# A kernel of gated cross-attention and a routed feed-forward layer: another split of the centring between GpSimd and VectorE, and new instruction orders on all engines

## The chip, the cores and the metric

The kernel runs on one core of a Trainium2 chip. The metric is the device time of one execution in microseconds; the median of several runs is given. The engines are called PE (TensorE), DVE (VectorE), ACT (ScalarE), POOL (GpSimd) and SP (SyncE, which here only issues DMAs).

## The reference

x is (2, 512, 1024), ctx is (2, 1024, 1024), both float32. Cut to what matters:

```python
q1 = fake_quant(layernorm(x), s1, z1)      # round to 0..255, back to (q - z) * s
q2 = fake_quant(ctx, s2, z2)
x = x + tanh(g_xattn) * matmul(q1, q2)
h = layernorm(x)
routing = softmax(h[:, 179:-1].mean(1) @ router_W.T + router_b)
base = h @ W.T + b
lora = sum over 8 experts of routing * (h @ A_e.T) @ B_e.T * 2
x = x + tanh(g_ffn) * (base + lora)
```

## The kernel before, in words

x is cut into eight tiles of 128 rows: tiles 0 to 3 are batch 0, 4 to 7 batch 1. The context of each batch is cut into eight row blocks of 128; blocks 0 to 7 are batch 0's. Each batch passes through two stages.

**Attention.** ACT rounds a context block to 8 bits (`quantise_ctx`, L564), and somebody subtracts 128 and makes fp16 of it (`centre_ctx`): for batch 0 POOL for the blocks in `BY_POOL` (L484) and DVE for the others (L769), for batch 1 ACT. For a tile of x, DVE takes the layer norm's statistics (`ln1_stats`, L724 to L741), POOL the reciprocal root (`ln1_rsqrt`, L474), DVE rounds to 8 bits (`quantise_x`, L764), ACT makes fp16 rows (`centre_x`, L557). The rows must be transposed: tiles 0 to 2 by PE (`transpose_xq`, L1152), tiles 3 to 7 by DMA (`transpose_rows`, L326), as `XQ_BY_DMA` says. PE then multiplies, for tiles 0 and 1 block by block as they come (`attend_step`, L1179), for the others in halves of four blocks (`attend_half(t, n, part)`, L1191; n is the half of the columns). The zero point's part comes from the sums of the context's columns (`column_sum_step`, L1204). `warm_up` (L1159) multiplies constants and has no result. DVE adds both into x (`attention_out` L810, `correct_x` L800).

**Feed-forward.** Second layer norm; the normalised rows are split in a high and a low part of a 4-byte format, and so is the weight, which arrives in 12 pieces: 0 to 7 are W (512 KB each), 8 and 9 are A, 10 and 11 are B (256 KB each). ACT makes the high part (`piece_high`, L578), POOL the low part (`piece_low`, L497). PE multiplies high by high, high by low and low by high: `base_term(t, n, term, h)` (L1264) does one of the three for four row blocks, `base` (L1232 to L1234) all three. Tiles 0 and 1 of batch 0 are normalised by ACT (`normalised`, L584) and transposed by PE (`transpose_xhat`, L1227); the other tiles are transposed by DMA in a high and a low part (`transpose_high`, `transpose_low`, L334 and L342), and copied by ACT (`high_back`) and DVE (`low_back`). `lora_down` and `lora_up` are the two products with A and B, the router's weights come in between (`router`, `softmax`, `route_column`, `routed_t`). ACT adds a constant for each row (`add_row_constant`), POOL the bias (`add_bias`, L504), DVE the accumulated product (`final`, L933), and SP stores.

Three pairs of PSUM banks hold what PE accumulates. Which tile uses which pair is fixed (`attend_acc`, `base_acc`), and PE waits for the last reader of a bank. No scheduler runs: for each engine the order of its steps is written out by hand as a list of calls, and each step waits on counters for what it needs. An engine does its steps strictly in the order of its list. All large DMAs go through SP's queue, in the order of SP's list: x, the context, and the weight pieces, then DMA transposes, batch 1's context and the stores. A piece of W lands where a quantised context block lay, so it waits for ACT:

```python
def load_piece(i):
    if i < W_PIECES:
        sp.wait_ge(ctx_u8_ready, 2 * (i % W_HALF) + 2)
def transpose_rows(t):
    sp.wait_ge(xq_rows_ready, 2 * (t + 1))
```

Of the kernel before, what the change touches and what calls it, by code (L numbers as in the profile page):

```python
# [21 lines left out]
def gated_block(nc, x, ctx, scalars, w_t, a_t, b_t, bias, router_t, router_b, out):  # L22
# [29 lines left out]
    with ExitStack() as stack:  # L52
# [192 lines left out]
        BY_POOL = (1, 3, 5)  # L245
# [66 lines left out]
        def _(sp):  # L312
# [54 lines left out]
            def load_bias():  # L367
                sp.dma_start(gbias[:, :], bias.broadcast_to([P, O])).then_inc(bias_in, 16)
# [69 lines left out]
            store(3, 0)  # L438
            transpose_high(5)
            transpose_low(5)  # L440
            transpose_high(6)
            transpose_low(6)
            transpose_high(7)
            transpose_low(7)
            store(3, 1)
# [13 lines left out]
        def _(pool):  # L459
# [27 lines left out]
            def sum_early(c):  # L487

                wait_centred(pool, c)
                if c >= 2:  # L490
                    pool.wait_ge(early_sums, c - 1)
                nc.gpsimd.tensor_tensor(ctx_colsum[:, :], ctx_q[:, 0, :] if c == 1 else ctx_colsum[:, :],
                                        ctx_q[:, c, :], ALU.add).then_inc(early_sums, 1)

# [15 lines left out]
            centre_ctx(1)  # L510
            centre_ctx(3)
            ln1_rsqrt(2)
            centre_ctx(5)
# [7 lines left out]
            piece_low(4)  # L521
            piece_low(5)
            ln2_rsqrt(2)
            piece_low(6)
            ln1_rsqrt(4)
            piece_low(7)
            ln2_rsqrt(3)
            add_bias(0)
            piece_low(8)
            piece_low(9)  # L530
            add_bias(1)
            piece_low(10)
            piece_low(11)
            ln1_rsqrt(5)
            add_bias(2)
            ln1_rsqrt(6)
            add_bias(3)
            ln1_rsqrt(7)
            ln2_rsqrt(4)
            ln2_rsqrt(5)  # L540
            ln2_rsqrt(6)
            ln2_rsqrt(7)
            add_bias(4)
# [6 lines left out]
        def _(act):  # L550
# [121 lines left out]
            high_rows(2)  # L672
            piece_high(8)
            high_back(2)
            add_row_constant(0)
            piece_high(9)
            piece_high(10)
            add_row_constant(1)
            high_rows(3)
            scaled_bias()  # L680
# [3 lines left out]
            add_row_constant(2)  # L684
            centre_ctx(8)
            quantise_ctx(9)
            quantise_ctx(10)
            router_exp(0)
            centre_ctx(9)
            quantise_ctx(11)  # L690
            centre_ctx(10)
            quantise_ctx(12)
            centre_ctx(11)
            centre_ctx(12)
            quantise_ctx(13)
# [3 lines left out]
            quantise_ctx(15)  # L699
            centre_x(5)  # L700
            centre_ctx(14)
            centre_ctx(15)
            centre_x(6)
            add_row_constant(3)
            centre_x(7)
            high_rows(4)
            high_back(4)
            high_rows(5)
            high_back(5)
            high_rows(6)  # L710
            high_back(6)
            high_rows(7)
            high_back(7)
            add_row_constant(4)
            add_row_constant(5)
            add_row_constant(6)
            router_exp(1)
# [4 lines left out]
        def _(dve):  # L722
# [49 lines left out]
            def sum_ctx(c):  # L772

                k = c - K
                wait_centred(dve, c)
                if k >= 2:
                    dve.wait_ge(colsum_done, k - 1)
                nc.vector.tensor_tensor(ctx_colsum[:, :], ctx_q[:, 0, :] if k == 1 else ctx_colsum[:, :],
                                        ctx_q[:, k, :], ALU.add).then_inc(colsum_done, 1)

# [182 lines left out]

            ln1_stats(0, 0)
            ln1_stats(0, 1)
            gains()
# [3 lines left out]
            ln1_stats(1, 0)  # L970
            ln1_stats(1, 1)
            transposed_xq(0, 0)
            transposed_xq(0, 1)
            centre_ctx(0)
            ln1_coef(1)
            ln1_stats(2, 0)
            quantise_x(1)
            centre_ctx(2)
            ln1_stats(2, 1)
# [12 lines left out]
            transposed_xq(2)  # L992
            correct_x(0, 0)
            attention_out(0, 1)
            ln2_stats(0, 0)
            correct_x(0, 1)
            attention_out(1, 0)
            ln2_stats(0, 1)
            attention_out(1, 1)
            ln2_coef(0)  # L1000
            correct_x(1, 0)
# [500 lines left out]
```

## Time and profile before

| | us |
|---|---|
| median of 3 runs | 166.42 (166.0 to 166.62) |
| the profiled execution | 165.99 |
| its span | 164.0 |
| PE busy | 154.4 |
| DVE, ACT, POOL busy | 120.8, 77.3, 59.9 |

The profile is of one execution, and all its times are from the start of its span. A busy PE means that a matmul was in flight: neighbours overlap, so the pace is read from start to start and not from the duration of one. A row with xN merges N instructions. In brackets is the time for which the engine sat idle ahead of a row and what ended it. The duration of a DMA row of SP's queue is the time to issue it; the transfer comes later.

### The profile page before, as it was taken

To read this page: it belongs to the slowest core of one execution; us is meant where nothing else is said; L and a number is where in the kernel's file an instruction comes from. 1 tells how busy PE (TensorE), PEld (TensorE's weight loads), DVE (VectorE), ACT (ScalarE), POOL (GpSimd) and SP (SyncE) were. 2 spreads that over 40 slices of the span, in tenths; PEclk is the share of its full clock that TensorE was granted. 3 is DMA by queue.
4 is the path that set the end of the run, shared out by engine and by line. 5 is a ranking of instruction groups with operands and counts; after the bars stand their busy time and mean duration, and the time that the engine had idled before them with its cause. 6 is when DMAs were issued, how large, how long until landed. Compare 5 with 4: busy or idle time off the path is not lost.

```text
span 164.0 us, 2217 instructions
## 1 busy us (share of the span) xinstructions
PE 154.4 (94%) x724; PEld 110.5 (67%) x724; DVE 120.8 (74%) x222; ACT 77.3 (47%) x89; POOL 59.9 (37%) x51
## 2 busy tenths in 40 slices
PE   0989998899999999999999999999999999999991
PEld 0334453488888887778886544688888878788880
DVE  0889989998798899947997699998946942454012
ACT  3387897557619499695980032520351903000000
POOL 3133447979583699610015011101010597100000
PEclk9999999999999999999999999999999999999998
DMA  3999999999155697451692037690093500023411
GB/s 101 387 418 413 397 388 166 334 383 359 58 71 152 156 268 258 151 230 71 193 144 46 0 37 210 191 205 0 0 132 68 128 0 0 0 81 136 170 64 64
DMA packets 28861, 27.18 MB, mean 166 GB/s; under 512 B 20018, under 2 KB 21298, under 8 KB 28850
## 3 DMA queue, kind: packets, MB, share of 16 engines
q1 hardware_dynamic: 28706, 27.04, 55.9%
q8 instruction: 6, 0.10, 0.3%
q14 instruction: 5, 0.04, 0.1%
q10 hardware_dynamic: 144, 0.00, 0.0%
HBM read 18.39 MB, written 4.19 MB: 138 GB/s over the span
## 4 chain that ended last, share of the span: by engine, by line
PE 80%; DMA 11%; SPq 4%; ACT 2%; issue 1%; DVE 1%; DVEq 0%; ACTq 0%
PE tr L1264 13%; PE acc L1264 13%; PE acc L1191 9%; PE acc L1232 8%; PE acc L1233 8%; PE acc L1234 8%; DMA w_land<-ctx 8%; PE tr L1233 3%; PE tr L1232 3%; PE tr L1234 3%; DMA xq_t<-raw 3%; PE t_ps L1232 2%; PE t_ps L1233 2%; PE t_ps L1234 2%; PE tr L1191 2%; SPq L356 2%
## 5 line engine op out<-in xcount | busy, mean ns | idle before, releaser
L504 POOL TENSOR_TENSOR x_sb<-x_sb,gbias 128x1024 f32<-128x1024 f32 x8 | 19.6, 2458 | 28.7 <-ACT x_sb L621 24.6
L724 DVE BATCH_NORM_STATS2 stats<-x_sb 128x6 f32<-128x512 f32 x32 | 21.5, 683 | 0.6 <-DMA x_sb<-x 0.4
L497 POOL TENSOR_TENSOR w_lo<-w_land,w_hi 128x1024 fp32r<-128x1024 f32 x8 | 20.0, 2513 | 2.2 <-ACT w_hi L578 2.2
L1191 PE MATMUL acc<-ctx_q,xq_t 128*128 128x512 f16 x80 | 18.8, 380 | 1.0 <-DMA xq_t<-raw 1.0
L1232 PE MATMUL acc<-w_hi,xt_hi 128*128 128x512 f32 x48 | 19.0, 396 | 0.0
L1233 PE MATMUL acc<-w_lo,xt_hi 128*128 128x512 f32 x48 | 18.7, 390 | 0.0
L1234 PE MATMUL acc<-w_hi,xt_lo 128*128 128x512 f32 x48 | 18.7, 389 | 0.0
L479 POOL TENSOR_TENSOR rstd<-var_eps,neg_half 128x1 f32<-128x1 f32 x8 | 5.0, 619 | 31.5 <-DVE var_eps L821 31.5
L615 ACT ACTIVATE xt_hi<-raw 128x1024 fp32r<-128x1024 f16 x6 | 6.4, 1062 | 18.8 <-DMA raw<-raw 15.3
L557 ACT ACTIVATE raw<-xq_u,mid_neg 128x1024 f16<-128x1024 uint8 (+1 forms) x9 | 9.4, 1047 | 11.3 <-issue 9.4
L1191 PEld LDWEIGHTS acc<-ctx_q,xq_t 128*128 128x128 f16 x80 | 7.4, 98 | 10.6 <-DMA xq_t<-raw 1.5
L608 ACT ACTIVATE raw<-x_sb,ln_bias,rstd 128x1024 f16<-128x1024 f32 x6 | 7.4, 1236 | 10.0 <-DVE ln_bias L826 10.0
L564 ACT ACTIVATE early_u<-w_land,par,inv_s 128x1024 uint8<-128x1024 f32 x8 | 9.8, 1235 | 4.5 <-DMA w_land<-ctx 4.4
L1159 PE MATMUL acc<-ones 128*128 128x512 f16 x22 | 7.6, 510 | 4.3 <-DMA x_sb<-x 4.3
L933 DVE SCALAR_TENSOR_TENSOR x_sb<-acc,th,x_sb 128x512 f32<-128x512 f32 x10 | 7.3, 748 | 5.1 <-PE acc L1234 5.1
L810 DVE SCALAR_TENSOR_TENSOR x_sb<-acc,gain,x_sb 128x512 f32<-128x512 f32 x14 | 10.4, 744 | 0.0
L564 ACT ACTIVATE ctx_u<-raw,par,inv_s 128x1024 uint8<-128x1024 f32 x8 | 9.7, 1230 | 1.4 <-DMA raw<-ctx 1.4
L1232 PEld LDWEIGHTS acc<-w_hi,xt_hi 128*128 128x128 f32 x48 | 9.0, 188 | 2.0
L1234 PEld LDWEIGHTS acc<-w_hi,xt_lo 128*128 128x128 f32 x48 | 9.0, 188 | 1.9
L851 DVE CAST xt_lo<-raw 128x1024 fp32r<-128x1024 f16 x6 | 7.7, 1288 | 3.5 <-DMA raw<-raw 2.9
L1233 PEld LDWEIGHTS acc<-w_lo,xt_hi 128*128 128x128 f32 x48 | 9.0, 188 | 1.8
L474 POOL TENSOR_TENSOR rstd<-var_eps,neg_half 128x1 f32<-128x1 f32 x8 | 5.7, 708 | 12.1 <-DVE var_eps L741 12.0
(123 smaller groups left out, 343.3 us busy)
## 6 DMA issues: line engine op xcount, KB each, us to landing
w_land<-ctx SPq DMA_DIRECT2D x8, 512.0 KB, 9.0
w_land<-w_t SPq DMA_DIRECT2D x8, 512.0 KB, 7.8
raw<-ctx SPq DMA_DIRECT2D x8, 512.0 KB, 4.1
out<-x_sb SPq DMA_DIRECT2D x15, 256.0 KB, 2.4
x_sb<-x SPq DMA_DIRECT2D x7, 512.0 KB, 8.1
x_sb<-x SPq DMA_DIRECT2D x2, 256.0 KB, 3.8
a_land<-a_t SPq DMA_DIRECT2D x2, 256.0 KB, 8.4
gbias<-bias SPq DMA_DIRECT2D x1, 512.0 KB, 10.6
```

The lines of the kernel that those rows point to most:

```text
L497: nc.gpsimd.tensor_tensor(pieces[i][2], piece_raw(i), pieces[i][1].bitcast(F32), ALU.subtract).then_inc(w_lo_done, 1)
L504: nc.gpsimd.tensor_tensor(x_sb[:, t % XS, :], x_sb[:, t % XS, :], gbias[:, :], ALU.add).then_inc(xb_ready, 1)
L557: nc.scalar.activation(xq_rows(t)[:, cols], xq_u8[:, cols], ACT.Identity, bias=mid_neg[:, :], accum_out=total).then_inc(xq_rows_ready, parts)
L564: nc.scalar.activation(ctx_8bit(c), ctx_raw(c), ACT.Identity, bias=par[:, Z2:Z2 + 1], scale=inv_s[:, 1:2]).then_inc(ctx_u8_ready, 1)
L724: return nc.vector.bn_stats(stats[:, i, h, :], x_sb[:, t % XS, h * 512:(h + 1) * 512])
L810: nc.vector.scalar_tensor_tensor(out=sl, in0=attend_acc(t)[n][:, :], scalar=gain[:, 0:1], in1=sl, op0=ALU.mult, op1=ALU.add).then_inc(x1_d ...
L851: nc.vector.tensor_copy(xt_lo[:, t % TB, :, :], by_block(xhat_rows(t)[3])).then_inc(xt_lo_ready, NH)
L1191: mm = nc.tensor.matmul(attend_acc(t)[n][:, :], xq_t[:, t % TB, k, :], ctx_q[:, k, n * 512:(n + 1) * 512], start=(k == 0), stop=(k == K - 1))
L1232: nc.tensor.matmul(dst, lhs_hi, rhs_hi, start=first, stop=False)
L1233: nc.tensor.matmul(dst, lhs_hi, rhs_lo, start=False, stop=False)
L1234: return nc.tensor.matmul(dst, lhs_lo, rhs_hi, start=False, stop=last)
L1264: nc.tensor.matmul(base_acc(t)[n][:, :], lhs[:, t % TB, k, :], rhs[:, k, n * 512:(n + 1) * 512], start=(term == "hi_hi" and k == 0), stop= ...
```

## The change

`BY_POOL` becomes (0, 2, 4), and the lists of calls of all five engines are permuted. No step is added or removed. POOL's unused helper `sum_early` moves to DVE. PE's list from tile 3's attention to tile 0's first base term is as before, at the same place behind the same steps. Cut to its core:

```diff
-        BY_POOL = (1, 3, 5)
+        BY_POOL = (0, 2, 4)
...
             load_x_half(0)
             load_x_half(1)
+            load_x(1)
             load_ctx(0)
-            load_x(1)
+            load_x(2)
             load_ctx(1)
             load_ctx(2)
-            load_x(2)
             load_ctx(3)
+            load_x(3)
             load_ctx(4)
-            load_x(3)
             load_ctx(5)
+            load_piece(9)
             load_ctx(6)
             load_ctx(7)
             load_piece(0)
...
             load_piece(2)
             load_piece(3)
+            load_piece(8)
             transpose_rows(3)
             load_piece(5)
-            load_piece(9)
+            load_piece(11)
+            load_bias()
+            load_piece(10)
+            load_piece(6)
             load_piece(7)
-            load_piece(6)
+            load_router()
             load_x(4)
-            load_piece(8)
-            load_bias()
-            load_x(5)
-            load_piece(10)
-            load_piece(11)
-            load_router()
             load_x(6)
             transpose_high(2)
             transpose_low(2)
+            load_x(5)
...
             store(0, 0)
             store(0, 1)
+            transpose_rows(4)
             load_x(7)
-            transpose_rows(4)
             transpose_rows(5)
-            transpose_rows(6)
-            transpose_rows(7)
             store(1, 0)
-            transpose_high(4)
             store(1, 1)
             store(2, 0)
             store(2, 1)
+            transpose_rows(6)
+            transpose_rows(7)
+            transpose_high(4)
             transpose_low(4)
...
             ln1_rsqrt(0)
             ln1_rsqrt(1)
-            centre_ctx(1)
-            centre_ctx(3)
+            centre_ctx(0)
             ln1_rsqrt(2)
-            centre_ctx(5)
+            centre_ctx(2)
+            centre_ctx(4)
             ln1_rsqrt(3)
...
             quantise_ctx(4)
+            centre_x(2)
             quantise_ctx(5)
             quantise_ctx(6)
             quantise_ctx(7)
-            centre_x(2)
             piece_high(0)
             centre_x(3)
...
             piece_high(5)
+            scaled_bias()
             piece_high(6)
-            piece_high(7)
             normalised(1, 0)
             normalised(1, 1)
+            piece_high(7)
             xt_high(1, 0)
...
             centre_x(7)
             high_rows(4)
+            add_row_constant(3)
             high_back(4)
...
             transposed_xq(0, 0)
+            ln1_coef(1)
+            ln1_stats(2, 1)
+            quantise_x(1)
             transposed_xq(0, 1)
-            centre_ctx(0)
...
+            centre_ctx(1)
+            row_constant(0)
+            ln1_coef(2)
             ln1_stats(3, 0)
+            quantise_x(2)
+            centre_ctx(3)
             transposed_xq(1)
-            ln1_coef(2)
-            centre_ctx(4)
-            quantise_x(2)
             ln1_stats(3, 1)
+            centre_ctx(5)
+            ln1_coef(3)
             centre_ctx(6)
-            row_constant(0)
+            quantise_x(3)
             centre_ctx(7)
-            ln1_coef(3)
-            quantise_x(3)
+            transposed_xq(2)
+            row_constant(1)
             attention_out(0, 0)
-            transposed_xq(2)
             correct_x(0, 0)
...
             transpose_xq(0, 0)
             transpose_xq(0, 1)
+            attend_step(0, 0)
+            column_sum_step(0)
             warm_up(4)
-            column_sum_step(0)
+            attend_step(0, 1)
             column_sum_step(1)
-            attend_step(0, 0)
-            attend_step(0, 1)
+            warm_up(2)
             column_sum_step(2)
+            transpose_xq(1)
             attend_step(0, 2)
-            warm_up(2)
-            transpose_xq(1)
             column_sum_step(3)
             attend_step(0, 3)
             attend_step(1, 0)
             attend_step(1, 1)
             attend_step(1, 2)
+            attend_step(0, 4)
+            column_sum_step(4)
+            transpose_xq(2)
+            column_sum_step(5)
             attend_step(1, 3)
-            attend_step(0, 4)
-            attend_step(1, 4)
-            column_sum_step(4)
+            column_sum_step(6)
             attend_step(0, 5)
-            column_sum_step(5)
-            attend_step(1, 5)
             attend_step(0, 6)
             attend_step(0, 7)
-            transpose_xq(2)
-            column_sum_step(6)
             column_sum_step(7)
+            attend_step(1, 4)
+            attend_step(1, 5)
             attend_step(1, 6)
+            attend_half(2, 0, 0)
             attend_step(1, 7)
-            attend_half(2, 0, 0)
             attend_half(2, 0, 1)
...
             base_term(0, 0, "lo_hi", 0)
+            base_term(0, 1, "hi_hi", 0)
             base_term(0, 0, "hi_lo", 1)
-            base_term(0, 1, "hi_hi", 0)
+            transpose_xhat(1, 0)
             base_term(0, 1, "lo_hi", 0)
-            base_term(0, 1, "hi_hi", 1)
-            transpose_xhat(1, 0)
             transpose_xhat(1, 1)
...
             lora_up(0, 0)
             lora_up(0, 1)
             lora_up(1, 0)
+            base(3, 0, 0, halfk)
             lora_up(1, 1)
-            base(3, 0, 0, halfk)
-            base(3, 1, 0, halfk)
+            base(3, 0, halfk, K)
+            base_term(2, 0, "hi_lo", 1)
             lora_up(2, 0)
+            attend_half(4, 0, 0)
+            attend_half(4, 0, 1)
             lora_up(2, 1)
-            base(3, 0, halfk, K)
-            attend_half(4, 0, 0)
             column_sums()
-            attend_half(4, 0, 1)
-            base(3, 1, halfk, K)
             attend_half(4, 1, 0)
             lora_up(3, 0)
+            attend_half(5, 0, 0)
             attend_half(4, 1, 1)
-            attend_half(5, 0, 0)
             attend_half(5, 0, 1)
-            lora_up(3, 1)
-            attend_half(6, 0, 0)
+            base(3, 1, 0, halfk)
+            base(3, 1, halfk, K)
             attend_half(5, 1, 0)
             attend_half(5, 1, 1)
-            attend_half(6, 0, 1)
-            attend_half(6, 1, 0)
-            attend_half(6, 1, 1)
             attend_half(7, 0, 0)
+            lora_up(3, 1)
             attend_half(7, 0, 1)
             attend_half(7, 1, 0)
             attend_half(7, 1, 1)
...
             lora_up(6, 1)
+            base(7, 1, 0, halfk)
             base(7, 0, halfk, K)
-            base(7, 1, 0, halfk)
             lora_up(7, 0)
             base(7, 1, halfk, K)
             lora_up(7, 1)
```

## Rows read from the trace of the kernel before

**Rows 1.** The page: busy time by engine, and the granted clock in its 40 slices.
```profile
PE 154.4 (94%) x724; PEld 110.5 (67%) x724; DVE 120.8 (74%) x222; ACT 77.3 (47%) x89; POOL 59.9 (37%) x51
...
PEclk9999999999999999999999999999999999999998
```

**Rows 2.** Stretches: us, busy of PE, PEld, DVE, ACT, POOL, granted clock, DMA share, GB/s.
```profile
29.20:160.60 131.40, 131.37 (x614) 100.50 (x614) 96.61 (x167) 56.45 (x65) 47.27 (x29) 1.00 0.49 133
160.60:164.00 3.40, 0.03 (x1) 0.00 (x0) 0.87 (x2) 0.00 (x0) 0.00 (x0) 0.82 0.23 77
```

**Rows 3.** The chain that ended last, 7 to 30 us: start, us, what.
```profile
7.09 12.45 DMA w_land<-ctx
...
24.25 4.94 DMA xq_t<-raw
```

**Rows 4.** PE's timeline: start, us, instruction, count, idle before.
```profile
29.23 2.77 PE L1191 MATMUL acc<-ctx_q,xq_t 128*128 128x512 f16 x12 [0.99 <-DMA xq_t<-raw]
...
40.86 1.03 PE L1227 MATMUL tr<-ident,xhat 128*128 128x128 f32 x8
...
98.71 6.21 PE L1191 MATMUL acc<-ctx_q,xq_t 128*128 128x512 f16 x28
...
106.60 1.07 PE L1264 MATMUL tr<-w_lo,xt_hi 128*128 128x512 f32 x4
107.51 1.07 PE L1264 MATMUL tr<-w_hi,xt_hi 128*128 128x512 f32 x4
```

**Rows 5.** SP's timeline, x tile 4 and piece 8; then their landings.
```profile
28.29 0.52 SPq L320 DMA_DIRECT2D x_sb<-x  x1
28.86 0.43 SPq L361 DMA_DIRECT2D a_land<-a_t  x1
...
DMA to landing us min/median/max: 9.5/9.5/9.5
...
DMA to landing us min/median/max: 9.8/9.8/9.8
```

**Rows 6.** Timeline 10 to 14 us: POOL's centring of a block, and DVE's.
```profile
10.80 1.04 POOL L484 TENSOR_SCALAR ctx_q<-early_u 128x1024 f16<-128x1024 uint8 x1
11.23 1.17 DVE L769 TENSOR_SCALAR ctx_q<-early_u 128x1024 f16<-128x1024 uint8 x1
...
13.75 0.68 DVE L769 TENSOR_SCALAR ctx_q<-early_u 128x1024 f16<-128x1024 uint8 x1
```

**Rows 7.** SP's timeline, 79 us; landings of tiles 4's and 5's transposes; two stretches.
```profile
79.06 0.34 SPq L320 DMA_DIRECT2D x_sb<-x  x1
79.50 18.68 SPq L326 DMA_TRANSPOSE xq_t<-raw  x4
...
DMA to landing us min/median/max: 4.8/4.8/4.8
...
DMA to landing us min/median/max: 3.8/3.8/3.8
...
26.00:27.00 1.00, 1.00 (x6) 0.41 (x5) 1.00 (x3) 0.12 (x1) 1.00 (x1) 1.00 1.53 48
...
81.00:82.00 1.00, 1.00 (x6) 0.82 (x5) 1.00 (x3) 1.00 (x3) 0.00 (x0) 1.00 0.92 340
```

**Rows 8.** Landing of piece 5; issue and landing of pieces 7 and 6; ACT's timeline.
```profile
DMA to landing us min/median/max: 5.0/5.0/5.0
...
L361 SPq DMA_DIRECT2D w_land<-w_t x2: 468/486/505, 27.2 to 27.8; - x2
...
DMA to landing us min/median/max: 7.9/8.3/8.7
...
36.49 2.01 ACT L578 ACTIVATE w_hi<-w_land 128x1024 fp32r<-128x1024 f32 x2 [1.17 <-DMA w_land<-w_t]
38.40 1.50 ACT L584 ACTIVATE xhat<-x_sb,ln_bias,rstd 128x512 f32<-128x512 f32 x2
```

**Rows 9.** PE's timeline, the warm-up matmuls at the start.
```profile
4.29 6.01 PE L1159 MATMUL acc<-ones 128*128 128x512 f16 x16 [4.29 <-DMA x_sb<-x]
```

More of the change, by code:

```diff
@@ L672, in _ @@
             high_rows(2)
+            high_back(2)
+            high_rows(3)
+            add_row_constant(0)
+            add_row_constant(1)
             piece_high(8)
-            high_back(2)
-            add_row_constant(0)
             piece_high(9)
             piece_high(10)
-            add_row_constant(1)
-            high_rows(3)
-            scaled_bias()
+            add_row_constant(2)
             high_back(3)
@@ L699, in _ @@
             quantise_ctx(15)
+            centre_ctx(14)
             centre_x(5)
-            centre_ctx(14)
             centre_ctx(15)
             centre_x(6)
-            add_row_constant(3)
             centre_x(7)
             high_rows(4)
+            add_row_constant(3)
             high_back(4)
@@ L709, in _ @@
             high_back(5)
+            add_row_constant(4)
             high_rows(6)
+            high_rows(7)
             high_back(6)
-            high_rows(7)
             high_back(7)
-            add_row_constant(4)
+            router_exp(1)
             add_row_constant(5)
             add_row_constant(6)
-            router_exp(1)
             add_row_constant(7)
@@ L779, in sum_ctx, with sum_early @@
                                         ctx_q[:, k, :], ALU.add).then_inc(colsum_done, 1)
+            def sum_early(c):
+                wait_centred(dve, c)
+                if c >= 2:
+                    dve.wait_ge(early_sums, c - 1)
+                nc.vector.tensor_tensor(ctx_colsum[:, :], ctx_q[:, 0, :] if c == 1 else ctx_colsum[:, :],
+                                        ctx_q[:, c, :], ALU.add).then_inc(early_sums, 1)
             def row_constant(t):
@@ L962, in _ @@
                                     ALU.mult).then_inc(gsteps, 1)
+            gains()
             ln1_stats(0, 0)
             ln1_stats(0, 1)
-            gains()
+            ln1_stats(1, 0)
             ln1_coef(0)
@@ L1080, in _ @@
             ln2_stats(4, 1)
+            correct_x(5, 0)
             attention_out(5, 0)
-            final(3, 1)
             ln2_coef(4)
+            ln2_norm(4)
+            low_rows(4)
+            ln2_stats(5, 0)
             correct_x(5, 1)
@@ L1431, in _ @@
             attend_half(7, 1, 1)
+            base_term(4, 0, "hi_hi", 0)
+            attend_half(6, 0, 0)
+            attend_half(6, 0, 1)
+            base_term(4, 0, "hi_lo", 0)
+            base_term(4, 0, "hi_hi", 1)
+            attend_half(6, 1, 0)
+            attend_half(6, 1, 1)
             base_term(4, 1, "hi_hi", 0)
-            base_term(4, 0, "hi_hi", 0)
+            base_term(4, 0, "hi_lo", 1)
+            base_term(4, 1, "hi_hi", 1)
             base_term(4, 1, "hi_lo", 0)
-            base_term(4, 0, "hi_hi", 1)
-            base_term(4, 0, "hi_lo", 0)
-            base_term(4, 1, "hi_hi", 1)
+            base_term(4, 1, "lo_hi", 1)
             base_term(4, 1, "hi_lo", 1)
+            base(5, 0, 0, halfk)
             base_term(4, 0, "lo_hi", 0)
-            base_term(4, 0, "hi_lo", 1)
+            base(5, 0, halfk, K)
             base_term(4, 0, "lo_hi", 1)
-            base_term(4, 1, "lo_hi", 1)
-            base(5, 0, 0, halfk)
-            base(5, 0, halfk, K)
             base(5, 1, 0, halfk)
+            base(5, 1, halfk, K)
+            base(6, 1, 0, halfk)
             base_term(4, 1, "lo_hi", 0)
-            base(5, 1, halfk, K)
             base(6, 0, 0, halfk)
-            base(6, 1, 0, halfk)
-            base(6, 0, halfk, K)
-            router(1)
-            lora_down(1, 0, halfk)
-            lora_down(1, halfk, K)
-            route_column(1)
-            base(6, 1, halfk, K)
+            lora_down(1, 0, halfk)
+            router(1)
+            lora_down(1, halfk, K)
+            base(6, 1, halfk, K)
+            route_column(1)
+            base(6, 0, halfk, K)
             lora_up(4, 0)
@@ L1458, in _ @@
             lora_up(5, 0)
+            lora_up(5, 1)
             base(7, 0, 0, halfk)
-            lora_up(5, 1)
             lora_up(6, 0)
             lora_up(6, 1)
+            base(7, 1, 0, halfk)
             base(7, 0, halfk, K)
-            base(7, 1, 0, halfk)
             lora_up(7, 0)
```

196 lines of the change are left out of this document (90 added, 106 removed).

## The prediction

> **What bounds the kernel now.** I read the page first, for which engine is full: TensorE (PE) is busy for 154.4 of 164.0 us and no other engine comes near it [rows 1]. The windows say where PE is not full: from 29.20 to 160.60 us it is busy for all but 0.03 us, and its matmuls are the same before and after the change; the 3.4 us behind 160.6 are the last output pieces [rows 2], and what is left of its 9.6 idle us lies ahead of 29.2. So the end moves by what moves the point from which PE never stops again, plus any new hole. The chain of waits shows that point [rows 3]: the last block of the context (row block 7), ScalarE's and VectorE's quantising of tiles 2 and 3, the DMA transpose of tile 3's rows (issued 24.25, landed 29.2), and PE. The PE timeline shows the hole: 0.99 us put down to that transpose [rows 4]. That 0.99 us is also nearly all that can be won.
>
> **How far PE itself gets.** The loads stand in one full queue: context block 7, issued at 7.09, lands 12.45 us later, at 19.5 [rows 3]. The change puts piece 9 (256 KB) ahead of it and of block 6. What 256 KB cost is read between x tile 4, issued 28.29 and landed 9.5 later (37.8), and piece 8, issued 28.86 and landed 9.8 later (38.7): 0.85 us [rows 5]. Block 7 then lands at 20.4. The swaps ahead of it (x1 before block 0, x2 before block 1, x3 before block 4) exchange equal loads of 512 KB, some 1.3 us each: x tiles come 1.3 to 2.6 us earlier, blocks 0, 1, 2 and 4 come 1.3 later (1.4 lie between the landings of pieces 7 and 6, 27.2+7.9 and 27.8+8.7 [rows 8]). The first attention step waits for GpSimd: block 0 is quantised by 9.3, the second reciprocal root done about when it was (POOL was free of it at 10.80), centring 1.04 [rows 6], so 11.9; before, the first attention matmul started at 13.3. GpSimd's centring of blocks 0, 2 and 4 thus costs the end nothing: its cover is the arrival of block 7, and VectorE centres that one in both versions. Were that cover gone, 1.04 instead of 0.68 a block [rows 6] would cost 0.36 each.
>
> For block 7: quantise 1.24 after landing, behind block 6's, to 21.8 (before: 20.8); VectorE then does quantise_x(3) and the centring, to 22.7 (before: 21.5). Behind it PE has 28 matmuls (attention 0 step 7, its column sum, attention 1 steps 4 to 7, tile 2's 16). 28 such fp16 matmuls in a row took 6.21 with the end of the last [rows 4]. PE comes to tile 3's attention at 28.8, 0.6 later than the 28.24 at which its wait began (29.23-0.99 [rows 4]). Tile 3 stands in the same place of PE's order as before; "later" can only come from its data.
>
> **Tile 3's transpose.** Its rows are ready at 24.1 in both versions (quantise_x(3) ends at 22.0; ScalarE turns it to fp16 by 24.1). On the queue it now finds piece 9's 0.85 us and piece 8's 0.85 us more ahead. Before, its data moved from about 25.3, when piece 3's were done; now not before 27.0. How long it takes from there is not fixed. One end: the same 3.9 us as before, which lands it at 30.9. The other: tile 4's transpose, issued at 79.50 behind a 512 KB load issued 0.44 earlier; that load's bytes moved until 82.0, at 340 GB/s in the last slice, and the transpose landed 4.8 after issue, at 84.3, so 2.3 behind the load's bytes; its follower, tile 5's, with no load ahead took 3.8 from issue [rows 7]. This gives 29.4. Both include loads that come behind or beside. I expect the upper part, since pieces 5, 11 and the bias follow at once, as pieces 5 and 7 did in the slower case. PE goes on at 29.4 to 30.9 instead of 29.23.
>
> The page "DMA: Bandwidth & Descriptors" of the Trainium skill, section "Queues, rings and completion order", has descriptors consumed in ring order on each DMA engine. It speaks against this change: by it the transpose stands behind both pieces, and the sum would be the 1.7 us of the upper end. The delay of tile 4's transpose [rows 7] agrees; no row shows the order on one DMA engine.
>
> **A second place that gives the same.** Tile 1's normalised rows are made by ScalarE behind piece_high(6). Piece 6, issued at 27.8, landed 8.7 later, at 36.5, and ScalarE had waited 1.17 us for the pair [rows 8]. The queue now has piece 8, piece 11, the bias and piece 10 ahead of piece 6 and piece 7 no longer: 256+256+512+256-512 = 768 KB net, 2.1 us by 1.4 per 512 KB, so 38.6. ScalarE: 1.05 for the piece, 0.75 for half a tile [rows 8]: PE can transpose tile 1 from 40.4. PE did so at 40.86, having eight base terms behind tile 0's transpose; now six, so two fours of matmuls, 1.81 us [rows 4], come later. Without delay it would stand there at 40.86-1.81 = 39.05; from 40.4 on it is 1.35 late. These two do not add: whoever is late at tile 3 is not late again here. Even with tile 3's rows at 29.4, this wait lifts the shift to 1.3. It needs piece 6's lateness to be repeated: from piece 5 (issued 25.6, landed 5.0 later, at 30.6) to piece 7 (35.1) there are 4.5 us for piece 9 and piece 7 [rows 8], which by the prices above are 2.3. These 2.2 us are bound to no bytes; without them the wait is gone.
>
> **The rest of the orders.** PE's matmuls are only permuted. I went through the waits with the durations of the rows. Closest: base(3, 0) starts 2.1 us after lora_up(0, 0) did, and needs its final, 0.75 of VectorE: free. Tile 4's attention, now before lora_up(2, 1) and base(3, 1): its rows no longer have load_x(7) ahead, so about 3.8 from issue, and stand 1.5 us before need. Tile 7's attention now comes before tile 6's: quantise_x(7), ScalarE 1.2, 3.8 for the transpose, some 1.0 before need. add_row_constant(3) is moved behind high_rows(4), so add_bias(3) of 2.4 us on GpSimd ends some 3 us before tile 6's bank must be free. In batch 1's base terms VectorE's work (layer norm, low rows) ends 3 to 5 us ahead. SP passes stores and transposes by each other: stores (1, 0) to (2, 1) now stand ahead of tile 6's and 7's transposes, their finals are done by then, and 1.2 us of issue each is in the margins. query and router steps lie 2 us or more ahead. All at zero; the cover is that PE has 0.7 to 5 us of other matmuls in front of each, and each would cost its lateness if it went. The six late warm-up matmuls (1.3 us) only fill holes ahead of 20 us. The tail keeps its last three steps and 3.4 us [rows 2]: zero.
>
> **Sum.** PE's unbroken stretch starts late by 0.2 to 1.7 us through tile 3, and by 1.3 in effect through piece 6: I take 1.4. The profiled run took 165.99 (span 164.0 and 2.0 around it), which would be 167.4; the median of the runs is 0.43 above it, 166.42, so I say 167.8. One per cent is 1.7 us; about 0.5% (0.83 us) is what a measurement of this kernel can tell from no change.
>
> **Rivals.**
> (a) The transpose overlaps the pieces and piece 6 comes without its straggling part. Then tile 3's rows land by 29.2, 5 us after issue as now, PE stands ready at 28.8, and the time is 165.7 to 166.7, likeliest 166.2, so on the other side by 0.2: the hole of 0.99 shrinks by PE's 0.4. It decides where the landing is below 29.2. For it: the DMA moved only 48 GB/s in the slice from 26 to 27 us [rows 7], so the transpose is not all transfer. Against: tile 4's delay. With halfway cases (landing below 30.0, piece 6 by 37.5) 0.36.
> (b) PE's hole, now 1.9 instead of 0.99 us and in a stretch with several smaller ones, makes the clock fall. Price: the sixteen warm-up matmuls at the start took 6.01 us [rows 9], where sixteen at the pace of the 28 above take 3.6, so 2.4 more, most of them at the lower of the two levels (1.2 instead of 2.4 GHz). 167.8+2.4 = 170.2. The granted clock is at full in all slices of the page but the last [rows 1], through the hole of 0.99 us too (the slice of the first matmuls also reads full, so this row is not sharp). Chance 0.05. "TensorE: Matmul & The Clock Gate" of the Trainium skill, section "HAM oscillation", says that waiting for DMA between matmuls can put the clock back to half; no wait in this trace shows it.
> (c) One of the free margins isn't: tile 7's rows or a VectorE step that waits on GpSimd's use of SBUF (the widest such row: a centring of 0.68 us that took 1.17 [rows 6]) costs PE 0.5 to 1.2 us more: 168.3 to 169.0. Chance 0.14.
> (d) As forecast, 0.40. The rest of 0.05 would be shorter than 165.6: block 7 and tile 3's rows both early, for which no row speaks; PE's 28 matmuls behind block 7 allow 0.9 us at most.
> Slower by over 0.5% holds (b), (c) and most of (d): 0.58. Within 0.5%: 0.36. Faster: 0.06. The range for 8 in 10 leaves out (b), the rest, and of (a) the low end: 166.0 to 169.2.
>
> **What would show it.** Right: block 7 landing at about 20.4, the wait of PE for xq_t at 1 to 2.2 us, its end near 30 to 31; or PE waiting for tile 1's normalised rows at 40; PE full from there on; last matmul near 162. Wrong: tile 3's rows landed by 29.3 and no wait at 39 to 40; a hole behind 45 us; a granted clock below full between 25 and 45; a tail longer than 3.4.

## The result, and the profile after

The changed kernel took 168.48 us (median of 4 runs, 167.93 to 168.68), the kernel before 166.52 (4 runs, 166.0 to 166.88): a ratio of 1.0108, 95% interval 1.0068 to 1.0147, slower by 1.1 to 2.4 us (the bare medians differ by 1.96 us, 1.2%). The profiled execution took 168.52 us with a span of 166.5; that of before 165.99 and 164.0, so the pair of traces has to explain 2.5 us. The traced execution of the kernel before was the fastest of its four, 0.5 us below their median, and that of the changed kernel was near its own median: the pair shows some 0.5 us more than the medians do.

The page first, as in [rows 1]: the same 724 matmuls and the same busy time of TensorE, at the full clock in every slice. No engine works longer; the 2.5 us are idle time of TensorE.

```profile
PE 154.5 (93%) x724; PEld 110.4 (66%) x724; DVE 121.9 (73%) x222; ACT 77.4 (47%) x89; POOL 59.5 (36%) x51
...
PEclk9999999999999999999999999999999999999999
```

Stretches, with the columns of [rows 2]: from the matmul that had waited for tile 3's rows to the last one, and the tail.

```profile
30.81:163.08 132.27, 131.37 (x614) 100.30 (x614) 95.89 (x165) 56.57 (x64) 45.05 (x29) 1.00 0.46 126
163.08:166.50 3.42, 0.00 (x0) 0.00 (x0) 0.88 (x2) 0.00 (x0) 0.00 (x0) 0.93 0.23 77
```

The same 131.37 us of matmuls as before lie in a stretch of 132.27 instead of 131.40. So the stretch starts 30.81-29.20 = 1.61 us later (with the 1.58 of the two rows of the wait, 30.81 against 29.23), and it has 0.90 us of idle time in it that was not there. The tail is 3.42 us, as before. 1.6 and 0.9 are the 2.5.

PE's timeline has both places, with the columns of [rows 4], and a few rows around them.

```profile
11.85 0.59 PE L1179 MATMUL acc<-ctx_q,xq_t 128*128 128x512 f16 x2 [0.66 <-POOL ctx_q L484]
...
14.51 0.61 PE L1179 MATMUL acc<-ctx_q,xq_t 128*128 128x512 f16 x2 [0.78 <-DVE ctx_q L761]
...
17.77 0.39 PE L1204 MATMUL misc<-ctx_q,ones 128*128 128x512 f16 x1 [0.49 <-DVE ctx_q L761]
...
26.86 2.75 PE L1191 MATMUL acc<-ctx_q,xq_t 128*128 128x512 f16 x12
30.81 2.76 PE L1191 MATMUL acc<-ctx_q,xq_t 128*128 128x512 f16 x12 [1.20 <-DMA xq_t<-raw]
33.41 0.60 PE L1227 MATMUL tr<-ident,xhat 128*128 128x128 f32 x4
...
40.64 0.60 PE L1227 MATMUL tr<-ident,xhat 128*128 128x128 f32 x4
...
72.34 0.38 PE L1304 MATMUL misc<-one,route_row 1*128 1x1 f32 x2 [0.90 <-DVE route_row L911]
```

Before the change the one hole between the first warm-up matmuls and tile 3 was this:

```profile
12.45 0.39 PE L1204 MATMUL misc<-ctx_q,ones 128*128 128x512 f16 x1 [0.85 <-DVE ctx_q L769]
```

The first place is the one forecast. PE came to tile 3's attention at 29.61 (30.81-1.20) and waited 1.20 us; the chain of waits gives the transpose as 6.78 us from its issue at 23.99, where it was 4.94 [rows 3]. PE's arrival, 28.24 before, was forecast at 28.8. It was 29.6, 1.37 us later than before, because PE had 2.24 us of holes in its first 18 us instead of 0.85: three waits for a centring (0.66 for GpSimd, 0.78 and 0.49 for VectorE) and one of 0.31 for ScalarE's rows of tile 0. Behind 17.77 PE ran full up to tile 3, as it had behind 12.45 before, so it was not block 7 that set its pace, in either version. The 40.64 row carries no wait: the second place of the prediction did not bind in this execution.

The second hole, at 72.34, was forecast by no step. Timeline of VectorE, ScalarE and GpSimd, in the 7 us before it:

```profile
65.40 0.15 DVE L903 TENSOR_REDUCE z_nmax<-z_row 1x1 f32<-1x8 f32 x1
65.66 0.67 DVE L716 BATCH_NORM_STATS2 stats<-x_sb 128x6 f32<-128x512 f32 x1
67.61 2.35 DVE L770 TENSOR_TENSOR ctx_colsum<-ctx_q 128x1024 f16<-128x1024 f16 x1 [1.28 <-ACT ctx_q L565]
69.89 0.14 DVE L909 RECIPROCAL z_inv<-z_tot 1x1 f32<-1x1 f32 x1
70.07 2.22 DVE L911 TENSOR_SCALAR route_row<-z_exp,z_inv 1x128 f32<-1x128 f32 x1
...
66.44 2.17 ACT L565 ACTIVATE ctx_q<-ctx_u,mid_neg 128x1024 f16<-128x1024 uint8 x2
68.53 0.29 ACT L625 ACTIVATE z_exp<-z_row,z_nmax 1x8 f32<-1x8 f32 x1
...
67.01 5.20 POOL L496 TENSOR_TENSOR x_sb<-x_sb,gbias 128x1024 f32<-128x1024 f32 x2
```

Read from the end: PE wants `route_row`, which VectorE finished at 72.29. It started on the softmax's last part only at 69.89, since `sum_ctx(9)` now stands ahead of `softmax(0)` in its order; that sum waited 1.28 us for ScalarE's centring of block 9 and then took 2.35 us, where the same operation (`L778` in the kernel before) needed 0.68. Both long VectorE instructions outlast one of GpSimd's two bias additions: these take 2.41 and 2.85 us and end at 69.42 and 72.21; the sum ends 0.54 us behind the first, `L911` 0.08 us behind the second. The same stretch of the kernel before, which the prediction had not looked at this closely (the last row is PE's):

```profile
65.60 0.13 DVE L909 RECIPROCAL z_inv<-z_tot 1x1 f32<-1x1 f32 x1
65.77 2.39 DVE L911 TENSOR_SCALAR route_row<-z_exp,z_inv 1x128 f32<-1x128 f32 x1
...
65.67 2.40 POOL L504 TENSOR_TENSOR x_sb<-x_sb,gbias 128x1024 f32<-128x1024 f32 x1
...
68.83 0.38 PE L1304 MATMUL misc<-one,route_row 1*128 1x1 f32 x2
```

`route_row` was done at 68.16 and used at 68.83: the margin was 0.67 us already, with the stretched instruction inside it. The page "SBUF — State Buffer" of the Trainium skill, section "Who interferes with whom", says that a VectorE instruction of certain forms (a `tensor_scalar` in a two-port mode, or one with two SBUF inputs beside a reading GpSimd) is blocked until GpSimd's instruction has ended, where that one began first. No row says in which mode `L911` runs, but its times agree: 70.07+2.22 = 72.29, 0.08 us behind GpSimd's end; in batch 1, with GpSimd idle, the same `L911` took 0.27 us. By these numbers the hole needs both, the order and the additions beside it; the runs below change the order alone, and none moves GpSimd's additions.

### The profile page after: what moved, and what is told of

Its sections match the earlier page's. It is cut to its first block, busy times and chain, and to the rows that moved or that the text cites. A ratio compares the mean times of both kernels' runs of the same rounds, so it can differ in the third digit from the quotient of the medians.

```text
span 166.5 us, 2218 instructions
## 1 busy us (share of the span) xinstructions
PE 154.5 (93%) x724; PEld 110.4 (66%) x724; DVE 121.9 (73%) x222; ACT 77.4 (47%) x89; POOL 59.5 (36%) x51
## 4 chain that ended last, share of the span: by engine, by line
PE 56%; DVE 12%; DMA 12%; ACT 5%; issue 3%; DVEq 0%; SPq 0%; ACTq 0%
PE tr L1264 9%; PE acc L1232 8%; PE acc L1191 8%; PE acc L1233 8%; PE acc L1234 8%; DMA raw<-raw 5%; DMA xq_t<-raw 4%; PE tr L1234 3%; PE tr L1232 3%; PE tr L1233 3%; DMA raw<-ctx 3%; DVE xhat L835 2%; PE tr L1191 2%; ACT early_u L556 2%; DVE stats L716 2%
## 5 line engine op out<-in xcount | busy, mean ns | idle before, releaser
L496 POOL TENSOR_TENSOR x_sb<-x_sb,gbias 128x1024 f32<-128x1024 f32 x8 | 19.5, 2455 | 29.6 <-ACT x_sb L613 29.6
L716 DVE BATCH_NORM_STATS2 stats<-x_sb 128x6 f32<-128x512 f32 x32 | 21.6, 683 | 0.1
L1191 PE MATMUL acc<-ctx_q,xq_t 128*128 128x512 f16 x80 | 19.1, 380 | 1.2 <-DMA xq_t<-raw 1.2
L489 POOL TENSOR_TENSOR w_lo<-w_land,w_hi 128x1024 fp32r<-128x1024 f32 x8 | 19.0, 2386 | 2.6 <-ACT w_hi L570 2.6
L1179 PE MATMUL acc<-ctx_q,xq_t 128*128 128x512 f16 x32 | 8.2, 379 | 1.4 <-DVE ctx_q L761 0.8
```

Source lines behind the costliest of these rows:

```text
L489: nc.gpsimd.tensor_tensor(pieces[i][2], piece_raw(i), pieces[i][1].bitcast(F32), ALU.subtract).then_inc(w_lo_done, 1)
L496: nc.gpsimd.tensor_tensor(x_sb[:, t % XS, :], x_sb[:, t % XS, :], gbias[:, :], ALU.add).then_inc(xb_ready, 1)
L716: return nc.vector.bn_stats(stats[:, i, h, :], x_sb[:, t % XS, h * 512:(h + 1) * 512])
L1179: mm = nc.tensor.matmul(attend_acc(t)[n][:, :], xq_t[:, t, k, :], ctx_q[:, k, n * 512:(n + 1) * 512], start=(k == 0), stop=(k == K - 1))
L1191: mm = nc.tensor.matmul(attend_acc(t)[n][:, :], xq_t[:, t % TB, k, :], ctx_q[:, k, n * 512:(n + 1) * 512], start=(k == 0), stop=(k == K - 1))
```

## The experiments

Each is an edit of one of the two kernels, of orders alone but for the two with another `BY_POOL`, and each was timed beside the kernel before. That one took 166.5 us beside the runs on the transpose ahead, the softmax, both repairs and the pieces moved; 166.61 beside piece 8 alone and VectorE's half; and 166.47 beside the other four.

**Tile 3's transpose ahead of the two pieces**, in the changed kernel:

```diff
 load_ctx(5)
-load_piece(9)
 load_ctx(6)
...
 load_piece(3)
-load_piece(8)
 transpose_rows(3)
+load_piece(8)
+load_piece(9)
 load_piece(5)
```

> The changed kernel with tile 3's transpose issued ahead of pieces 8 and 9 (both right behind it, so that piece 5 and all that follows keep their place in the queue). Queue theory: the transpose lands at about 29.2 instead of 30.8, context block 7 about 0.8 us earlier, PE goes on when it comes there itself, at about 29.4; with the second hole at route_column(0) left as it is, 1.3 us faster than the changed kernel, about 1.2 us above the kernel before. Rival, PE and the new split of the centring set the end: PE comes to tile 3's attention no earlier than 29.5 and the time moves by under 0.4 us. Rival, the transpose is slow for a reason of its own (6.8 us from issue to landing whatever stands ahead): it lands at 30.5 or later still, no change. Rival, what is won is given back at route_column(0), because that hole is timed by VectorE's chain and not by PE: the second hole grows by what the first lost, no change in time.

Measured: 167.34 us (167.14 to 167.81, 6 runs), ratio 1.0060 (1.0040 to 1.0080), profiled 167.14 with a span of 165.0.

```profile
26.96 5.34 PE L1191 MATMUL acc<-ctx_q,xq_t 128*128 128x512 f16 x24
32.14 0.60 PE L1227 MATMUL tr<-ident,xhat 128*128 128x128 f32 x4
...
70.89 0.38 PE L1304 MATMUL misc<-one,route_row 1*128 1x1 f32 x2 [0.69 <-DVE route_row L911]
```

The 24 matmuls of attention 2 and 3 now run without a wait. The transpose, issued at 24.05, needed 4.6 us, and the first transpose of `xhat` comes at 32.14 instead of 33.41 (31.83 before the change: what is left, 0.3 us, is PE's own later arrival). The other hole stays, 0.69 us long.

**Softmax ahead of the column sum, the exponential ahead of the centrings**, in the changed kernel:

```diff
 # VectorE
+softmax(0)
 sum_ctx(9)
-softmax(0)
 # ScalarE
 quantise_ctx(10)
+router_exp(0)
 centre_ctx(9)
 centre_ctx(10)
-router_exp(0)
```

> The changed kernel with softmax(0) ahead of sum_ctx(9) on VectorE and router_exp(0) ahead of centre_ctx(9) on ScalarE, as they stood in the kernel before; nothing else. Theory: the second hole of PE (0.9 us ahead of route_column(0)) is the order of these steps; it goes, and nothing else is late there: 0.9 to 1.0 us faster than the changed kernel, PE's wait for tile 3's transpose as it was (end at 30.8). Rival: the hole comes from late context and layer norm steps ahead, whose lateness shows in another place a few us on: under 0.3 us faster. Rival: GpSimd's bias additions hold VectorE's softmax (2.2 us instead of 0.3) wherever it stands: half of the hole stays.

Measured: 167.90 us (167.43 to 168.15, 4 runs), ratio 1.0082 (1.0052 to 1.0113), span 166.0. No wait at `route_row` is left, though `L911` still took 2.47 us beside GpSimd. Tile 3's is there and longer, since its transpose was issued 0.4 us later in this execution; so the span is 0.5 us shorter and not 0.9:

```profile
31.30 1.90 PE L1191 MATMUL acc<-ctx_q,xq_t 128*128 128x512 f16 x8 [1.63 <-DMA xq_t<-raw]
```

**Only VectorE's half of that edit** (`softmax(0)` moved, `router_exp(0)` left):

> The changed kernel with one step moved: VectorE does softmax(0) ahead of sum_ctx(9). ScalarE's router_exp(0) stays behind the two centrings. Theory A (the hole at route_column(0) is made by VectorE, which stands 2.35 us in the column sum and another 1.3 waiting for ScalarE's block 9 before the softmax): PE no longer waits there, 167.9, as with both moves. Theory B (it is made by ScalarE, whose exp comes after 2 centrings): the hole keeps more than half of its 0.9 us and the time is 168.3 or more. Tile 3's wait of 1.2 to 1.6 us stays in both.

Measured: 167.62 us (167.3 to 168.01, 4 runs), ratio 1.0071 (1.0046 to 1.0097), span 165.8. VectorE and PE:

```profile
68.55 0.15 DVE L909 RECIPROCAL z_inv<-z_tot 1x1 f32<-1x1 f32 x1 [2.42 <-ACT z_exp L625]
68.73 2.45 DVE L911 TENSOR_SCALAR route_row<-z_exp,z_inv 1x128 f32<-1x128 f32 x1
71.11 0.67 DVE L770 TENSOR_TENSOR ctx_colsum<-ctx_q 128x1024 f16<-128x1024 f16 x1
...
71.48 0.38 PE L1304 MATMUL misc<-one,route_row 1*128 1x1 f32 x2
```

VectorE now waits 2.42 us for the late exponential and is still in time by 0.3 us (71.18 against 71.48). So the hole is VectorE's: the one step put ahead of the softmax. The sum, in its new place, takes 0.67 us. That is theory A.

**Both repairs together:**

> Both edits of e1 and e2 together in the changed kernel. If the two holes are the whole cause: 2.2 us faster than the changed kernel, within 0.4 us of the kernel before (166.5 to 167.0), PE full from about 29.4 on. If PE's own arrival at tile 3 (the new split of the centring and the order of attention) matters as well, it stays 0.3 to 0.5 us above the kernel before. If a third place is late: 1 us or more above it.

Measured: 167.29 us, in a wide spread (166.33 to 168.46, 10 runs), ratio 1.0043 (1.0014 to 1.0072). The profiled execution was the longest of them, 168.46 with a span of 166.7, and shows a third hole; SP, ScalarE and then PE:

```profile
29.92 2.34 SPq L361 DMA_DIRECT2D w_land<-w_t  x2
...
37.47 1.15 ACT L620 ACTIVATE gbias<-gbias,th 128x1024 f32<-128x1024 f32 x1 [1.36 <-DMA gbias<-bias]
39.48 1.06 ACT L570 ACTIVATE w_hi<-w_land 128x1024 fp32r<-128x1024 f32 x1 [0.86 <-DMA w_land<-w_t]
40.45 1.51 ACT L576 ACTIVATE xhat<-x_sb,ln_bias,rstd 128x512 f32<-128x512 f32 x2
...
41.30 0.66 PE L1227 MATMUL tr<-ident,xhat 128*128 128x128 f32 x4 [1.30 <-ACT xhat L576]
```

Neither of the two holes is there, but the second place of the prediction is: piece 6 landed 9.5 us after issue, at 39.5, ScalarE's normalised rows of tile 1 stood behind it, and PE waited 1.30 us. In the changed kernel piece 6 landed 7.7 us after issue, with the first repair alone 7.9, here 9.5. Each kernel has one profile, so that the landing also varies between executions of one kernel is inferred from the spread; with the holes ahead of it gone PE has no slack left there.

**Both, with tile 1's rows ahead of the bias and piece 6 in ScalarE's order:**

```diff
 piece_high(5)
+normalised(1, 0)
+normalised(1, 1)
 scaled_bias()
-piece_high(6)
-normalised(1, 0)
-normalised(1, 1)
-piece_high(7)
 xt_high(1, 0)
 xt_high(1, 1)
 high_rows(2)
+piece_high(6)
+piece_high(7)
 high_back(2)
```

> e3 with ScalarE's normalising of tile 1 ahead of the scaled bias and of pieces 6 and 7 (these two move behind high_rows(2)), so that PE's transpose of tile 1 no longer stands behind the landing of piece 6. Theory: the wide spread of e3 (166.3 to 168.5) is that wait, 1.30 us at 41 us in its profile, since piece 6 landed anywhere from 36.1 to 39.4 in the profiles so far: the hole at 41 is gone in every execution, the median falls from 167.3 to about 166.6 and the spread to under 1 us. Rival: the late landings delay everything that follows in the queue (tiles of x, later context) and show elsewhere: median and spread as e3's.

Measured: 166.51 us (166.23 to 166.75, 10 runs), ratio 1.0005 (0.9990 to 1.0020), span 164.5. ScalarE and PE:

```profile
36.65 1.52 ACT L576 ACTIVATE xhat<-x_sb,ln_bias,rstd 128x512 f32<-128x512 f32 x2 [0.95 <-DVE ln_bias L826]
...
39.44 0.60 PE L1227 MATMUL tr<-ident,xhat 128*128 128x128 f32 x4
```

The wait is gone, and so is the spread: 0.5 us where it was 2.1. With these three repairs the changed kernel is as fast as the one before, to 0.2%, with all its other moves. It does not beat it. The profiles show a rest: `xhat`'s first transpose comes at 32.21 instead of 31.83, since PE's early holes are still there, and the span is 164.5 instead of 164.0; the medians cannot tell so little.

**Piece 8 alone behind the transpose**, in the changed kernel, piece 9 left ahead:

> The changed kernel with piece 8 (256 KB) loaded behind tile 3's transpose instead of ahead of it; piece 9 stays ahead of context block 6. Theory A (each 256 KB ahead of the transpose costs its transfer, about 0.85 us): the transpose lands some 0.85 us earlier than in the changed kernel (issue to landing 5.9 instead of 6.8), the wait for it is about 0.4 us, the time 167.7. Theory B (only a load just ahead of the transpose lengthens it; piece 9 costs nothing by itself beyond PE's later arrival): issue to landing 4.6 or less, no wait at tile 3, the time 167.3 as with both pieces moved. Theory C (what counts is what comes behind): no change, 168.4.

Measured: 167.56 us (166.67 to 168.04, 8 runs), ratio 1.0051 (1.0030 to 1.0073), span 165.7; the chain of waits, and PE:

```profile
24.45 5.90 DMA xq_t<-raw
...
30.40 0.82 PE L1191 MATMUL acc<-ctx_q,xq_t 128*128 128x512 f16 x3 [0.50 <-DMA xq_t<-raw]
```

From issue to landing it is 6.78 us with both pieces ahead, 5.90 with one, 4.6 with none. Piece 8's 0.9 is theory A, near the 0.85 that the prediction took; piece 9's 1.3 is more, and it also stood ahead of context blocks 6 and 7. The issue is not the same in all (here 24.45, 0.46 us later than in the changed kernel, and PE came to tile 3 at 29.90), and the landings are 30.77, 30.35 and 28.65: the price of the pair, 2.1 us, is firmer than its split between the two.

**The two pieces moved ahead in the kernel before**, and nothing else:

```diff
 load_ctx(5)
+load_piece(9)
 load_ctx(6)
...
 load_piece(3)
+load_piece(8)
 transpose_rows(3)
 load_piece(5)
-load_piece(9)
 load_piece(7)
...
 load_x(4)
-load_piece(8)
 load_bias()
```

> The kernel before with only this part of the change: piece 9 ahead of context block 6, and piece 8 ahead of tile 3's transpose (both taken out of their old places). Queue theory: the transpose lands 1.6 us later, at 30.8, PE's wait for it ends there instead of at 29.2, and nothing else: 1.5 to 1.6 us slower than the kernel before, so about 168.1. Rival, the transpose's landing is tied to its issue (4.9 us): no change within 0.3 us. Rival, piece 9 alone delays context block 7 and with it PE by 0.8, and that is all that counts: 0.4 to 0.8 slower.

Measured: 168.38 us (168.2 to 170.1, 4 runs), ratio 1.0147 (1.0084 to 1.0209), span 166.3; SP's queue and PE:

```profile
25.16 1.33 SPq L326 DMA_TRANSPOSE xq_t<-raw  x1
...
31.00 2.33 PE L1191 MATMUL acc<-ctx_q,xq_t 128*128 128x512 f16 x10 [2.25 <-DMA xq_t<-raw]
```

The load order alone gives a start of the unbroken stretch at 31.0, 1.8 us later than in [rows 4], and about the loss of the whole change. The price is paid in two parts: the transpose took 5.8 us from issue to landing instead of 4.94, and it was issued at 25.16 instead of 24.25, since ScalarE made tile 3's rows at 23.90 instead of 22.98, behind context blocks that came later.

**The split alone, in the kernel before**: `BY_POOL = (0, 2, 4)`, and 0, 2, 4 for 1, 3, 5 in GpSimd's order, the other way in VectorE's.

> The kernel before with the split of the change alone (GpSimd 0, 2, 4; VectorE 1, 3, 5 in the places of 0, 2, 4), loads and orders as they were. If the headline of the change costs nothing by itself: within 0.3 us of the kernel before, the wait for tile 3's transpose still ends at 29.2. If it is what makes PE late: PE's wait is shorter or gone and the time is up by 0.3 us or more.

Measured: 166.65 us (166.19 to 167.37, 10 runs), ratio 1.0012 (0.9989 to 1.0035): no loss that can be told from zero, and at most 0.6 us. The trace is less clean than that:

```profile
29.65 2.76 PE L1191 MATMUL acc<-ctx_q,xq_t 128*128 128x512 f16 x12 [0.36 <-DMA xq_t<-raw]
```

The wait for tile 3 ends at 29.65 and not at 29.2, and PE came there at 29.29, 1.05 us later than before the change. The split makes PE later, as the second case of the expectation has it; most of that is hidden in the wait for the transpose, which had been 0.99 us.

**The split undone in the repaired kernel**: `BY_POOL = (1, 3, 5)` again, with the first two repairs and ScalarE's order as in the changed kernel behind them, and the same exchange of places.

> e3 with GpSimd centring blocks 1, 3 and 5 as before, VectorE 0, 2 and 4 in the places where it had 1, 3 and 5. If the split costs PE's arrival at tile 3 (VectorE had block 3 only at 17.7, PE waited 0.5 us for it): PE comes there up to 0.3 us earlier and the hole at 17.4 shrinks. If the split costs nothing because PE's work behind block 7 sets its arrival: start of the first transpose of tile 0 within 0.15 us of e3's (32.1 to 32.2 by the clock of that run's first warm-up), time as e3. GpSimd now gets no block before 10.6, VectorE has block 0 only after quantise_x(1), at 13.7 instead of 11.8: that alone could make the beginning worse.

Measured: 171.87 us (171.21 to 172.26, 4 runs), ratio 1.0338 (1.0298 to 1.0378), 4.6 us above the kernel with both repairs, span 169.1. PE, then its weight loads:

```profile
14.67 0.62 PE L1179 MATMUL acc<-ctx_q,xq_t 128*128 128x512 f16 x2 [3.45 <-DVE ctx_q L761]
...
15.93 1.91 PE L1159 MATMUL acc<-ones 128*128 128x512 f16 x4
...
26.31 0.39 PE L1204 MATMUL misc<-ctx_q,ones 128*128 128x512 f16 x1 [0.97 <-DVE ctx_q L761]
...
17.21 0.15 PEld L1179 LDWEIGHTS acc<-ctx_q,xq_t 128*128 128x128 f16 x1 [0.28 <-issue]
17.64 0.15 PEld L1179 LDWEIGHTS acc<-ctx_q,xq_t 128*128 128x128 f16 x1 [0.28 <-issue]
18.07 0.15 PEld L1204 LDWEIGHTS misc<-ctx_q,ones 128*128 128x128 f16 x1 [0.27 <-issue]
```

In these orders VectorE reaches its first block at 13.82, behind quantising x tiles that come earlier than before; in the changed kernel GpSimd begins it at 10.65. So with the new orders the new split is needed, while in the orders of before it could not be told from the old one. That the earlier x tiles are what makes it needed, and not the place of VectorE's first centring alone, was not tested.

**A try at a faster one**, in the kernel before: `transpose_rows(3)` ahead of `load_piece(3)`, and ScalarE's `piece_high(4)` behind `normalised(0, ·)`, `piece_high(6)` and `(7)` behind `normalised(1, ·)`.

> The kernel before with tile 3's transpose issued ahead of piece 3, and ScalarE's pieces 4, 6 and 7 behind the normalised rows that PE needs first. Queue theory: the transpose lands about 3.8 us after its issue at 24.2, at 28.0 to 28.4, PE's hole of 0.99 goes, piece 3 lands near 29 and is in time: 0.7 to 1.0 us faster than the kernel before, 165.6. Rival: the queue runs dry between piece 2 (24.0) and the transpose, all loads behind come 1.3 us later, and PE waits for piece 3's or a later piece's work instead: no gain.

Measured: 168.66 us in three runs (168.25 to 168.97), ratio 1.0136 (1.0097 to 1.0175). A fourth, the profiled one, took 171.33 and is left out of the ratio, so its rows are read for what waits on what, not for exact lengths.

```profile
31.83 1.06 ACT L578 ACTIVATE w_hi<-w_land 128x1024 fp32r<-128x1024 f32 x1 [5.44 <-DMA w_land<-w_t]
...
33.65 0.86 PE L1227 MATMUL tr<-ident,xhat 128*128 128x128 f32 x4 [2.16 <-ACT xhat L584]
```

Tile 3's rows landed at 28.7, half a microsecond earlier than before, and PE's wait for them was 0.41 us instead of 0.99. But piece 3, now behind them, came so late that ScalarE stood 5.44 us and PE 2.16. The gain of the transpose was paid back by the load it had passed, the rival of the expectation. The other three have no profile to show it.

## Why the prediction was right, and where it was not

The sign and the mechanism were right; the time of 168.48 is 0.7 above the 167.8 forecast, inside the range; the profiled execution took 168.52, 1.1 above the 167.4 forecast for it. By its steps:

- **What bounds the kernel** (PE's unbroken stretch, so only its start and new holes count): right: 131.37 us of matmuls in the stretch and a tail of 3.4, before and after.
- **Tile 3's transpose behind two pieces**: right. It landed at 30.8 (forecast 29.4 to 30.9, upper part), a shift of 1.6 us. The pieces alone make it as late in the kernel before (half of it there by a later issue, which the prediction did not have), and taking them away ends the wait. The DMA stood almost still behind the pieces, as between 26 and 27 us before [rows 7], but later; in the changed kernel the stretch reads:

```profile
28.00:28.60 0.60, 0.60 (x5) 0.25 (x4) 0.60 (x2) 0.60 (x2) 0.00 (x0) 1.00 0.08 8
```

- **How far PE gets** (28.8): 0.8 too early. What it says of block 7 came true (quantised at 21.85, centred at 22.76, forecast 21.8 and 22.7), but block 7 held PE in neither version. The prediction's "costs the end nothing" for the centring and "only fill holes ahead of 20 us" for the warm-up matmuls passed over the early holes, which grew by 1.39 us and are PE's whole lateness. This changed nothing in the end, since the transpose came still later, but it shrank the wait from the 1.9 us of rival (b) to 1.20, and it leaves 0.3 to 0.4 us when the transpose is repaired.
- **The second place, piece 6**: the mechanism is real, its certainty was not. It binds in the one profiled execution with both repairs (PE waited 1.30, piece landed 39.5) and not in the changed kernel's own, where piece 6 landed at 36.1 instead of the forecast 38.6 and ScalarE was through with it without a wait. So the 1.3 us "in effect through piece 6", by which the low end of the sum was lifted, was not what gave the shift. The prediction said that the 2.2 us of that landing bound to no bytes might not be repeated, and this is what varies. That such executions are the cause of the spread is supported by the spread, which went when the order was changed, and by one profile; single executions were not told apart.
- **"The rest of the orders", at zero**: the step that failed; it cost 0.90 us. "query and router steps lie 2 us or more ahead" was wrong before any change, since `route_row` was 0.67 us ahead; and "the widest such row: a centring of 0.68 us that took 1.17" was wrong too, since the trace of before has `L911` at 2.39 and one `L851` at 2.93 instead of 0.69. Rival (c) named the kind of mishap, with 0.5 to 1.2 us and a chance of 0.14; it came, at 0.9, on top of a forecast that held. "A hole behind 45 us" was also in the prediction's list of what would show it wrong, and the last matmul was to be near 162 and ended at 163.08: in this term it was wrong by its own signs, though the range holds the time.
- **The sum**: 1.6 for 1.4, plus 0.9 for 0 = 2.5 us on the profiled pair; the medians differ by 1.96. That the median is only 0.7 us off, less than the hole that was missed, is in part luck: the forecast added 0.43 us for the step from the profiled execution to the median, since that of the kernel before was a fast one, and the changed kernel's was a usual one.
- **The split costs nothing**: right in the time (1.0012, up to 0.6 us open), not in the trace: alone it brings PE to tile 3 1.05 us later, under the cover of the transpose and not of block 7. In the new orders it is needed.
- **The clock** (rival b): full throughout the changed kernel.

The repairs do not simply add up. From 1.0108 the transpose's takes the ratio to 1.0060, VectorE's alone to 1.0071, both to 1.0043, and the third to 1.0005. The first two leave 0.43%, which the third takes away: PE then meets the bias and piece 6 without slack.

## What to carry to other kernels

Where one engine is full from end to end, look for the instruction that restarts it, and ask of every load moved ahead of that transfer what it costs in time on the queue: here 1.8 to 2.1 us for two loads of 256 KB, a part of it by a later issue. Take margins between a step and its user from the two rows themselves, with the worst neighbour that the new order can give, not from a general look: a margin of 0.67 us was written down as 2. And when one repair brings less than its hole, profile again: the next place that is late may be one that binds only in some executions, and shows as spread first.

## What was not expected of the hardware

- **A tiny VectorE instruction can take as long as GpSimd's.** `L911`, 128 elements on one partition, took 2.22 to 2.47 us where it began early in a bias addition of 2.4 us on GpSimd, and 0.27 with GpSimd idle. With both repairs it began late in one and took 0.82 (66.83 to 67.65, the addition ended at 67.57): what counts is how much of GpSimd's instruction is left. `L835` took 2.73 instead of 0.81 beside the low parts of two pieces in the changed kernel (it ended at 46.09, GpSimd's pair at 45.54). Statistics (`L716`) kept to 0.68 beside the same additions.
- **The clock fell in one variant.** With the split undone, PE stood 3.45 us, and the fp16 matmuls behind it came 0.43 us apart (17.21, 17.64, 18.07) instead of 0.22. The stretch from 14.67 to 18.70 us, and the two us after it:

```profile
14.67:18.70 4.03, 4.03 (x11) 1.50 (x12) 2.78 (x5) 3.84 (x6) 0.86 (x1) 0.58 1.02 406
18.70:20.70 2.00, 2.00 (x17) 1.15 (x16) 0.18 (x1) 2.00 (x3) 1.04 (x1) 1.00 1.05 391
```

A granted clock of 0.58 is the lower of the two levels (1.2 of 2.4 GHz) for most of the stretch. The prediction had this as rival (b), for a hole of 1.9 us; holes of 1.2, 1.63 and 2.25 us left the clock full. The Trainium skill's "HAM oscillation" section in "TensorE: Matmul & The Clock Gate" has waits between matmuls put the clock back, and this run is where the trace agrees. Some 8 of the matmuls took 0.2 us more each, 1.7 us on PE. How much of that reached the end was not separated: PE had another hole of 0.97 us at 26.31, for a centring by VectorE, which in turn had waited 3.07 us for a transpose by PE and then took 2.30 us for a small step (`L739`) beside GpSimd.
